# Loading the first activation slabs beside the K/V weights in an attention and LoRA-FFN kernel

**Profile.** The page is one execution under the profiler, slowest core; times in us unless marked ns, Lnnn a source line. Parts: engine busy times, 40 slices in busy tenths (PEclk is TensorE's granted clock), DMA queues, the critical chain, the costliest instruction groups (busy, mean ns, idle before and its releaser), DMA issues.

```text
span 1547.7 us, 17168 instructions; the slowest of 8 cores (1532.6 to 1547.7 us)
## 1 busy us (share of the span) xinstructions
PE 1357.4 (88%) x6808; PEld 600.3 (39%) x6808; DVE 676.2 (44%) x877; ACT 123.2 (8%) x210; POOL 66.7 (4%) x72
## 2 busy tenths in 40 slices
PE   0398999999999997988988883489999999999985
PEld 0143443444444443433433332134444444444432
DVE  0022222222222222588888887045545454455533
ACT  0000000000000000101100110000001000010000
POOL 0010000100100000000000000000000000000000
PEclk9999999999999998999999996689999999999987
DMA  9659587776774554044442207942222231112201
GB/s 185 59 57 94 59 97 101 97 98 83 92 99 55 69 68 54 2 82 82 82 82 55 55 28 129 243 117 73 78 69 68 96 110 68 69 69 95 82 28 55
DMA packets 102943, 127.01 MB, mean 82 GB/s; under 512 B 4432, under 2 KB 86352, under 8 KB 98000
## 3 DMA queue, kind: packets, MB, share of 16 engines
q0 software_dynamic: 92784, 69.29, 34.5%
q1 hardware_dynamic: 7776, 39.85, 7.2%
q10 hardware_dynamic: 2304, 16.78, 3.1%
HBM read 170.02 MB, written 25.17 MB: 126 GB/s over the span
## 4 chain that ended last, share of the span: by engine, by line
PE 62%; DVE 19%; DMA 13%; issue 3%; ACT 1%; DVEq 1%; SPq 0%; POOL 0%; ACTq 0%; POOLq 0%
PE psB L486 14%; PE psA L452 14%; PE psA L304 12%; PE psA L307 12%; DMA u<-xt_full 8%; DMA sq_p<-brows 2%; DVE norm L594 2%; DMA xt_p2c<-wo_t 2%; DVE sq_p2b L568 1%; DVE sq_p L568 1%; PE psB L496 1%; PE psB L491 1%; DVE fpB L593 1%; DVE sqh L599 1%; DVE sqh L601 1%
## 5 line engine op out<-in xcount | busy, mean ns | idle before, releaser
L304 PE MATMUL psA<-u 128*128 128x512 bf16 x1024 | 391.6, 382 | 73.3 <-DMA u<-xt_full 71.8
L307 PE MATMUL psA<-u 128*128 128x512 bf16 x1024 | 391.0, 382 | 0.0
L486 PE MATMUL psB<-u,sqhT 128*128 128x512 bf16 x1024 | 234.6, 383 | 0.0
L524 DVE TENSOR_SCALAR u<-psA 128x512 f32<-128x512 f32 x64 | 44.3, 692 | 405.5 <-PE psA L312 405.5
L304 PEld LDWEIGHTS psA<-u 128*128 128x128 bf16 x1024 | 100.7, 98 | 203.3 <-issue 91.4
L452 PE MATMUL psA<-u,sq_p 128*128 128x512 bf16 x512 | 126.5, 396 | 31.8 <-DVE u L607 15.8
L307 PEld LDWEIGHTS psA<-u 128*128 128x128 bf16 x1024 | 100.8, 98 | 115.1 <-issue 3.2
L486 PEld LDWEIGHTS psB<-u,sqhT 128*128 128x128 bf16 x1024 | 100.2, 99 | 115.5 <-issue 4.1
L452 PE MATMUL psA<-u,sq_p2b 128*128 128x512 bf16 x512 | 121.0, 384 | 2.9 <-DVE fpA L625 2.9
L388 PE MATMUL psA<-u 128*128 128x512 bf16 x512 | 118.1, 384 | 4.9 <-DVE ksum_bc L541 2.6
L388 PE MATMUL psB<-u 128*128 128x512 bf16 x512 | 115.9, 379 | 2.3 <-DVE sq_p2b L568 2.3
(11 more groups left out here) (114 smaller groups left out, 936.4 us busy)
## 6 DMA issues: line engine op xcount, KB each, us to landing
u<-xt_full POOLq DMA_DIRECT2D x32, 1024.0 KB, 14.1
y<-fpB SPq DMA_DIRECT2D x16, 1024.0 KB, 6.1
u<-wq_t POOLq DMA_DIRECT2D x8, 1024.0 KB, 20.5
u<-xt_own POOLq DMA_DIRECT2D x8, 1024.0 KB, 10.3
u<-wbase_t POOLq DMA_DIRECT2D x8, 1024.0 KB, 18.8
xt_p2a<-x_own ACTq DMA_DIRECT2D x6, 1024.0 KB, 5.1
u<-wo_t POOLq DMA_DIRECT2D x5, 1024.0 KB, 15.6
xt_p2b<-x_own ACTq DMA_DIRECT2D x5, 1024.0 KB, 5.4
```

The costliest lines, as they stand in the source:

```text
L304: tensor.matmul(psK[par], lhs, wkv_sb[:, dc, 0:512], start=(dc == 0), stop=False, skip_group_check=True)
L307: tensor.matmul(psV[par], lhs, wkv_sb[:, dc, 512:1024], start=(dc == 0), stop=False, skip_group_check=True)
L486: tensor.matmul(psB[:, j * 512:(j + 1) * 512], sqhT[:, dc * 128:(dc + 1) * 128], wbase_sb[:, dc, j * 512:(j + 1) * 512], start=(dc == 0), ...
L524: op(vector.tensor_scalar(scr1[:, 0:512], psK[par], 0.0, None, ALU.min))
```

**Starting point.**

- measured time, median of 2 runs (lowest to highest): 1545.79 us (1540.39 to 1551.19)
- the profiled execution's own time: 1549.27 us
- its span, slowest core (fastest core): 1547.7 us (1532.6 us)
- TensorE (PE) matmuls busy: 1357.4 us (88%)
- VectorE (DVE) busy: 676.2 us (44%)
- ScalarE (ACT) busy: 123.2 us (8%)
- GpSimd (POOL) busy: 66.7 us (4%)
- mean DMA traffic of the core: 82 GB/s

**Reference program.**

```python
q = x @ Wq.T + bq; k = x @ Wk.T + bk; v = x @ Wv.T + bv   # x: (2, 8192, 2048); k, v have 512 columns
sq, sk = elu(q) + 1, elu(k) + 1                           # per head, 16 query heads, 4 K/V heads
kv = einsum('bhsd,bhse->bhde', sk, v)                     # sum over the whole sequence
attn = einsum('bhsd,bhde->bhse', sq, kv) / (sq . sk.sum(seq) + 1e-6)
x = layernorm(x + attn @ Wo.T)
base = x @ W_base.T + b_base
e = argmax(softmax(x @ router_W.T))                       # 8 experts of rank 16
x = layernorm(x + base + 2 * (onehot(e) * (x @ A.T)) @ Bw)
```

**Change tried.** The bias row's load goes first, and the K/V weights come in four DMAs of four chunks each, at most two under way, on two semaphores; the first tile waits for each quarter as it needs it. Slabs 0 and 1 are no longer loaded by GpSimd. SyncE's queue brings them as f32 in four halves of eight chunks into four tiles of 128 x 2048 that are free at that time (`fpA`, `fpB` and two of the staging tiles for Wo), and VectorE casts each half into the slab. The three staging loads of Wo chunks stand behind these on SyncE's queue; the first two wait until VectorE has read their tiles. Slabs from 2 on are loaded as before.

```diff
         def slab_wait(eng, g):
-            s = sXTe if g % 2 == 0 else sXTo
-            eng.wait_ge(s, 16 * (g // 2 + 1))
+            if g <= 1:
+                eng.wait_ge(sKVC, 2 * (g + 1))
+            else:
+                s = sXTe if g % 2 == 0 else sXTo
+                eng.wait_ge(s, 16 * (g // 2))
...
             tensor.wait_ge(sStp, 1)
-            tensor.wait_ge(sWLa, 32)
+            tensor.wait_ge(sWLa, 16)
...
                 for dc in range(16):
+                    if t == 0 and dc % 4 == 0:
+                        i = dc // 4
+                        tensor.wait_ge(sWKV[i % 2], 16 * (i // 2 + 1))
+                    elif t == 1 and dc == 0:
+                        tensor.wait_ge(sWKV[0], 32)
+                        tensor.wait_ge(sWKV[1], 32)
...
             vector.memset(onesr[:, :], 1.0).then_inc(sStp, 1)
+            stage_srcs = [fpA, fpB, xt_p2[0], xt_p2[1]]
+            for k in range(4):
+                vector.wait_ge(sSG[k], 16)
+                vector.tensor_copy(slab[k // 2][:, 8 * (k % 2):8 * (k % 2) + 8, :],
+                                   stage_srcs[k][:, :].rearrange(
+                                       "p (c n) -> p c n", c=8)).then_inc(sKVC, 1)
...
-            gpsimd.dma_start(out=wkv_sb, in_=wkv_t.rearrange("(c p) n -> p c n", p=128)
-                             ).then_inc(sWLa, 16)
+            wkv_src = wkv_t.rearrange("(c p) n -> p c n", p=128)
             gpsimd.dma_start(out=rowkv, in_=brows[:, 0:1024]).then_inc(sWLa, 16)
-            gpsimd.wait_ge(sWLa, 32)
+            for i in range(4):
+                if i >= 2:
+                    gpsimd.wait_ge(sWKV[i % 2], 16 * (i // 2))
+                gpsimd.dma_start(out=wkv_sb[:, 4 * i:4 * i + 4, :],
+                                 in_=wkv_src[:, 4 * i:4 * i + 4, :]
+                                 ).then_inc(sWKV[i % 2], 16)
+            gpsimd.wait_ge(sWKV[0], 32)
+            gpsimd.wait_ge(sWKV[1], 32)
+            gpsimd.wait_ge(sWLa, 16)
...
-            for s in range(NSLAB_ALL):
-                if s >= 2:
-                    gpsimd.wait_ge(sKVm, 2 * (s - 1))
+            for s in range(2, NSLAB_ALL):
+                gpsimd.wait_ge(sKVm, 2 * (s - 1))
...
             wo_src_s = wo_t.rearrange("(c p) n -> p c n", p=128)
+            xt_src = xt_full.rearrange("(c p) t -> p c t", p=128)
+            stage_dsts = [fpA, fpB, xt_p2[0], xt_p2[1]]
+            for k in range(4):
+                half = xt_src[:, 8 * (k % 2):8 * (k % 2) + 8,
+                              256 * (k // 2):256 * (k // 2) + 256]
+                sync.dma_start(out=stage_dsts[k][:, :].rearrange(
+                    "p (c n) -> p c n", c=8), in_=half).then_inc(sSG[k], 16)
             for k in range(3):
+                if k < 2:
+                    sync.wait_ge(sKVC, 3 + k)
                 sync.dma_start(out=xt_p2[k][:, :],
                                in_=wo_src_s[:, 10 + k, :]).then_inc(sSTG[k], 16)
```

More of the change, by code:

```diff
@@ L258, in build_nc @@
         sWO = [sem("sWOa"), sem("sWOb")]
+        sWKV = [sem("sWKVa"), sem("sWKVb")]
+        sKVC = sem("sKVC")
+        sSG = [sem("sSGa"), sem("sSGb"), sem("sSGc"), sem("sSGd")]
         sWOC = sem("sWOC")
```

**Forecast.** The start was taken as DMA-bound: 28.3 us weights, 10.4 staging, 13 to 19 slabs and 2 start sum to 54 to 60 us; first tile at 57 instead of 71.8 gains 15, giving 1531 us (1518 to 1543).

**After the run.** Run time went down by 0.72%.

| | before | after |
|---|---|---|
| median | 1546.85 us (16 runs) | 1536.52 us (17 runs) |
| ratio, 95% interval | | 0.9928 [0.9909, 0.9947] |
| profiled execution, its own time | 1549.27 us | 1530.45 us |
| its span, slowest core (fastest core) | 1547.7 us (1532.6 us) | 1528.9 us (1514.7 us) |

The ratio is worth 11.1 us (0.0072 x 1546.85), between 8.2 and 14.1 us by its interval.

The account below looks back on a forecast made before the run.

Parts of the forecast that it names:

- The first tile ends at 57 us instead of 71.8: At the start: last weight piece near 55 us, then a last quarter tile of about 2 us; 15 us gained.
- 1 KB packets cost 13 to 19 us for 4 MB: Slab loads at the start: 4096 f32 packets at the cast slabs' packet price give 18.6 us, estimated 13 to 19.
- the forecast's way to a slower kernel: At the start: packets cost 37 us, weights land at 78, first tile ends at 80, time 1554 us.
- The three Wo loads still go out early, so their 10.4 us are in the sum: At the start: three weight staging loads go out early behind the new slab loads, costing 10.4 us of DMA work.
- a case in which part of the staging falls behind the weights: At the start: some staging loads come after the K/V weights, and the gain is up to 24 us.
- The staging queue wins most of the bandwidth: At the start: as before, the staging queue takes most bandwidth, so the last weight piece is late, near 55 us.
- TensorE trickles at a low clock: At the start: everything queued goes ahead and TensorE works slowly at a low clock; only 6 us gained.
- The four casts are hidden: At the start: four slab casts on VectorE, 1.2 us each, add no time.
- The gain reaches the end: After the first tile: slab waits are only 8.9 us in six and work order is unchanged, so the gain should last.

**Why the prediction was right.**

The forecast was 1531 us, 1518 to 1543, with a likely gain of 15 us; measured were 1536.5 us and a gain of 11.1 us (8.2 to 14.1).

**The main cause** of the gain is that TensorE finishes its first token tile earlier, in the mean of the cores at 56.8 us instead of 71.5, in a start that is bound by DMA work. The kernels in between say what the 14.7 us are made of. Moving the three Wo loads of the kernel before to a late point, and nothing else, brought the first tile to 64.5 us, 7.0 us. The changed kernel with the weights still in one DMA, so with the slabs beside them and the Wo loads behind the slabs, ended it at 61.5 us, 3.0 us more. Cutting the weights into pieces brought the last 4.7 us. In the mean core span these three steps are 7.2, 1.3 and 3.9 us, where 1.3 us is no more than such means differ between executions of one kernel. In this order, then, the largest part is the side effect on the Wo loads, and loading the slabs beside the weights is the smallest; in another order the shares differ, since the Wo loads put back in front of the slabs in the changed kernel cost 4.3 us at the first tile and 3.1 us in the core span.

The gain is no larger because both slabs, 4 MB, now run beside the weights. With slab 1 behind the weights and all Wo loads late, the first tile ended at 47.9 us, and the kernel took 0.9864 of the time before, against 0.9928 for the change. The change did nothing elsewhere: the 63 tiles after the first took 520.7 us where they had taken 522.4, and the stages behind took 945.5 us and 945.7.

**The first tile ends at 57 us instead of 71.8.** Right in size in the mean of the cores, 56.8 us, but by errors that offset each other, so the closeness is luck. On the profiled core it was 63.3 us against 72.1. The forecast had the last weight piece near 55 us and 2 us for the last quarter of the tile; in the mean the piece was used at 52.3 us and 4.5 us passed from there to VectorE's first operation on the tile.

**1 KB packets cost 13 to 19 us for 4 MB.** A little low: 19.6 us for 3.94 MB, so 20.9 us. The price taken from the cast slabs (18.6 us) was the better end of the range, and 37 us, the forecast's way to a slower kernel, did not come.

**The three Wo loads still go out early, so their 10.4 us are in the sum.** This step failed. The first two staging loads wait for the casts of slab 1, and the third stands behind them in the same queue. They left at 44 to 50 us (the first) and 54 to 58 us (the others), when TensorE was at its first two tiles and slab 2 not yet issued. What that move is worth stands above: 7.0 us at the first tile in the kernel before, with a ratio of 0.9941 [0.9915, 0.9967] that overlaps most of the change's own interval, and 4.3 us in the changed kernel. The forecast did name a case in which part of the staging falls behind the weights, with up to 24 us gained. The case came, and the gain was 14.7 us at the first tile.

The sum came out near all the same, because other terms were off. It had 28.3 us of weights, 10.4 of Wo, 13 to 19 of slabs and 2 of start, about 57 us. Until the last weight piece was used, the rows of the changed kernel give in the mean of the cores 24.8 us of all engines for the weights and 21.8 us for SyncE's queue (the slabs and 0.6 MB of Wo). With 2 us of start that is 48.6 us of 52.3, so for 3.7 us more the engines were not full. On the profiled core, where the piece came at 58.7 us, more was lost. These are stretches of the changed kernel: PE busy, weight loads, DVE, ACT and POOL busy (with counts), the granted clock of TensorE, the DMA share and GB/s.

```profile
38.00:45.00 7.00, 0.29 (x2) 0.00 (x0) 0.00 (x0) 0.00 (x0) 0.00 (x0) 0.70 1.02 168
45.00:50.00 5.00, 0.00 (x0) 0.00 (x0) 1.23 (x1) 0.00 (x0) 0.00 (x0) 0.50 0.56 112
50.00:55.00 5.00, 3.57 (x8) 1.02 (x8) 0.00 (x0) 0.00 (x0) 0.00 (x0) 0.56 0.91 232
55.00:58.50 3.50, 0.00 (x0) 0.00 (x0) 1.23 (x1) 0.00 (x0) 0.00 (x0) 0.90 0.11 37
58.50:68.00 9.50, 9.33 (x22) 2.93 (x23) 2.08 (x3) 0.63 (x1) 0.00 (x0) 0.50 0.59 221
68.00:73.00 5.00, 5.00 (x24) 1.97 (x21) 0.00 (x0) 0.00 (x0) 0.00 (x0) 0.99 0.01 3
```

From 45 to 50 us the DMA share is 0.56 and from 55 to 58.5 us 0.11, while TensorE waits for its fourth weight piece. Why the last packets trail so was not tried.

**The staging queue wins most of the bandwidth.** It did in the kernel before: 3.15 MB on SyncE's queue landed by 17.8 us while the 4.21 MB of weights took until 40. After the change the split was even, 3.94 against 3.65 MB in 45 us. The Trainium skill, page DMA: Bandwidth & Descriptors, section Queues, rings and completion order, states that each engine round-robins between the queues that have work. The traces agree that both queues go on side by side; they do not show an equal share of bytes in the kernel before.

**TensorE trickles at a low clock.** Named as a risk, with only 6 us gained at worst; it cost about 3 us. The granted clock was 0.50, the 1.2 GHz level, from 45 to 50 us after TensorE had stood idle since 38.3 us, and again from 58.5 to 68 us, so the last quarter of the first tile and part of the second ran at it (22 matmuls in 9.5 us, against 24 in 5.0 us behind). In the mean of the cores the second tile came 8.8 us after the first instead of 7.6, 1.2 us lost. The last quarter took 4.5 us in the mean; with slab 0 alone beside the weights and the Wo loads behind two tiles, one core multiplied it at a granted clock of 1.00 and took 2.5 us (from 45.8 to 48.3 us), so about 2 us of the 4.5 are the clock's by that one example.

**The four casts are hidden.** Held. VectorE began on the first tile at most 1.0 us after TensorE had started its last product, where it had been 0.5 us before. With the Wo loads in front it was 2.0 us on one core, because the cast of slab 1 stands ahead of that work in VectorE's order.

**The gain reaches the end.** Held, to within 3.4 us. The first tile came 14.7 us earlier in the mean of the cores, or 13.5 with the second tile's 1.2 us taken off, and the core span fell by 12.1 us; the two come from executions at different times. With the Wo loads alone moved to a late point it was 7.0 against 7.2 us; with slab 0 alone beside the weights and Wo late, 23.6 against 20.2 us, where a wait for slab 1 took part of it (10.3 us on the slowest core, none to 5.0 us on the others). It does not hold by itself: with the Wo loads moved to the moment when slab 2 is issued, 7.2 us were won in front and the kernel took 1.0015 of the time before, since the fifth tile, held by a wait of 3.9 to 9.7 us for slab 2, came 6 to 12 us later than at full speed.

**The 4 us between forecast and measurement**, 15 against 11.1 us, are not resolved: 15 less the 1.2 us lies within the interval of the gain, 8.2 to 14.1 us.

**What to carry to other kernels.**

In a start that is bound by DMA, add up the engine time of everything that is queued ahead of the last operand of the first tile, and take out what that tile does not need; here a slab that is needed two tiles later, together with a Wo chunk of a later stage, still cost 9 us (56.8 against 47.9). Then look where the work lands: a load that is moved away from the start must go where TensorE's next operand is not in flight, or the wait only changes its place. And when a change reorders a queue, follow every load behind the new ones, since their new wait can be part of the effect.

**What the runs showed of the hardware.**

- One core of each pair (0 and 1, 2 and 3, and so on) ends later than the other in the same execution: in the changed kernel at 1530.7 us in the mean against 1515.8 us, in the kernel before at 1542.4 against 1528.2 us. No pair of the changed kernel was less than 7.1 us apart in any execution counted, and the mean distance within a pair is 14.9 us, against 9.3 to 9.9 us between cores of different pairs. The difference arises in the first stage: with the Wo loads in front of the slabs, cores 0, 2 and 4 ended their first tile at 58.3 to 58.7 us and had no slab wait behind it, their neighbours 1, 3 and 5 at 62.4 to 64.9 us with 3.5 to 4.4 us of slab waits, and all six needed 943.2 to 946.7 us behind tile 64. The waits are part of the 8.1, 6.2 and 3.7 us by which the neighbours took longer between first and last tile; the rest of that is not accounted for. Which core of a pair is late changes from execution to execution. The Trainium skill, page HBM Reference, section Specifications (TRN2), says that the two cores of a domain share its bandwidth; the pattern fits that, but no run here had one core of a pair alone. The time of the kernel is that of the slowest core, so the mean of the cores is the steadier measure of an edit.
- The issue of a DMA on SyncE's queue can block: the third and fourth slab halves took 4.51 and 18.32 us to issue, the first two 0.43 and 0.56 us. The Wo loads of the same kernel, with 8 KB rows, took 0.34 to 0.42 us.
- The weights' DMA, 4 MB in bf16, cast on the way, landed in 29.1 to 30.3 us beside the bias row alone (the kernel before with the Wo loads behind two tiles) and in 37.0 to 38.9 us beside 3 MB of Wo: 8 us for loads to which the queue rows of the profile give 10.4 us of all engines.
- After long idling, the rows give a granted clock of 1.00 while the first matmuls still step at the lower level. In the kernel before, TensorE began at 62.87 us after 62.8 us of idleness:

```profile
62.80:66.10 3.30, 3.23 (x8) 1.20 (x9) 0.00 (x0) 0.00 (x0) 0.00 (x0) 1.00 0.69 89
66.10:72.00 5.90, 5.90 (x28) 2.41 (x27) 0.00 (x0) 0.00 (x0) 0.00 (x0) 1.00 0.25 34
```

The first stretch holds 8 matmuls in 3.3 us, 0.41 us each, the second 28 in 5.9 us, 0.21 us each. The step between matmuls is the safer reading of the clock at the start of a kernel.
